# A ring of six decays, half of it in SBUF, in a state-space kernel on eight cores

**Profiler page.** The page is one execution under the profiler, slowest core; times in us unless marked ns, Lnnn a source line. Parts: engine busy times, 40 slices in busy tenths (PEclk is TensorE's granted clock), DMA queues, the critical chain, the costliest instruction groups (busy, mean ns, idle before and its releaser), DMA issues.

```text
span 695.8 us, 6927 instructions; the slowest of 8 cores (688.6 to 695.8 us)
## 1 busy us (share of the span) xinstructions
PE 633.2 (91%) x2094; PEld 352.0 (51%) x2094; DVE 556.7 (80%) x608; ACT 423.5 (61%) x691; POOL 552.7 (79%) x246
## 2 busy tenths in 40 slices
PE   7959899889899988989989989899989999999997
PEld 4424344334344333434434434344567776668877
DVE  2169799799799889979979979999868777558346
ACT  1455845765675584684576567455548786475376
POOL 1179899999999999989999899979269999723056
PEclk7989999999999999999999999999999999997999
DMA  7052373234163240536324514310120000000000
GB/s 188 6 189 97 102 158 93 72 113 145 60 178 129 76 109 25 153 118 155 93 74 112 143 62 124 129 68 1 60 85 9 31 32 0 1 1 0 1 1 9
DMA packets 30517, 55.72 MB, mean 80 GB/s; under 512 B 4752, under 2 KB 6160, under 8 KB 30480
## 3 DMA queue, kind: packets, MB, share of 16 engines
q1 hardware_dynamic: 29616, 54.01, 27.2%
q10 hardware_dynamic: 864, 1.26, 0.6%
HBM read 54.61 MB, written 0.66 MB: 79 GB/s over the span
## 4 chain that ended last, share of the span: by engine, by line
PE 24%; POOL 8%; DVE 8%; ACT 6%; issue 4%; POOLq 0%; DVEq 0%; ACTq 0%
POOL f_gl L554 7%; PE m_y_ps L1300 4%; DVE m_h L1534 4%; PE a_kv_ps L832 2%; PE banks L1228 2%; DVE m_pd L1545 2%; PE banks L1266 1%; ACT m_a_ps L1420 1%; ACT f_g L525 1%; PE f_y_ps L446 1%; PE f_y_ps L440 1%; PE banks L1277 1%; ACT f_gh L530 1%; PE f_h_ps L416 1%; PE f_h_ps L414 1%
## 5 line engine op out<-in xcount | busy, mean ns | idle before, releaser
L1636 POOL TENSOR_TENSOR m_bx<-m_u,m_bb 128x1024 f32<-128x1024 f32 (+1 forms) x104 | 295.0, 2866 | 18.4 <-DVE m_u L1506 15.6
L1420 ACT ACTIVATE m_a_ps<-m_delta,m_aneg 128x512 f32<-128x512 f32 x256 | 173.3, 685 | 141.2 <-DVE m_h L1534 140.6
L1300 PE MATMUL m_y_ps<-m_pd,ident 128*128 128x512 f32 x352 | 168.1, 605 | 1.1 <-ACT m_y_ps L1432 1.1
L1534 DVE TENSOR_TENSOR_SCAN m_h<-m_a_ps,m_bx 128x512 f32<-128x512 f32 x128 | 147.7, 1207 | 24.7 <-ACT m_a_ps L1420 19.3
L1534 DVE TENSOR_TENSOR_SCAN m_h<-m_a_ps,m_carry,m_bx 128x512 f32<-128x512 f32 x128 | 155.3, 1265 | 14.2 <-POOL m_bx L1636 14.2
L554 POOL TENSOR_TENSOR f_gl<-f_g,f_gh 128x1024 fp32r<-128x1024 f32 (+1 forms) x48 | 105.3, 2209 | 23.4 <-ACT f_gh L530 22.9
L1300 PEld LDWEIGHTS m_y_ps<-m_pd,ident 128*128 128x128 f32 x352 | 68.3, 196 | 82.8 <-issue 74.1
L1646 POOL TENSOR_TENSOR m_pq<-m_h,m_cc 128x1024 f32<-128x1024 f32 x40 | 94.4, 2361 | 17.0 <-DVE m_h L1534 17.0
L1545 DVE TENSOR_TENSOR m_pd<-m_h,m_c_ps 128x1024 f32<-128x1024 f32 x88 | 106.1, 1206 | 1.9 <-PE m_c_ps L1313 0.6
L1313 PE MATMUL m_c_ps<-m_bc,m_bc_sel 128*128 128x512 f32 x88 | 54.6, 621 | 36.7 <-DVE m_pd L1545 36.0
L1300 PE MATMUL m_y_ps<-m_pq,ident 128*128 128x512 f32 x160 | 75.2, 592 | 0.0
(11 more groups left out here) (221 smaller groups left out, 898.3 us busy)
## 6 DMA issues: line engine op xcount, KB each, us to landing
m_bb<-rows SPq DMA_DIRECT2D x128, 256.0 KB, 4.0
m_cc<-rows SPq DMA_DIRECT2D x40, 256.0 KB, 4.8
f_w<-in_ew SPq DMA_DIRECT2D x8, 512.0 KB, 3.7
m_cw<-in_cw SPq DMA_DIRECT2D x3, 512.0 KB, 7.2
m_wp<-in_wp SPq DMA_DIRECT2D x3, 386.5 KB, 6.7
a_w<-in_aw SPq DMA_DIRECT2D x1, 538.0 KB, 3.4
x<-in_x SPq DMA_DIRECT2D x2, 256.0 KB, 6.3
m_cw<-in_cw ACTq DMA_DIRECT2D x1, 512.0 KB, 8.1
```

Of the source, the lines that this page charges most:

```text
L1300: mm = pe.matmul(y_ps[:, h, :], k.ident[:], p[:, h, :], start=False, stop=(at == STATES), skip_group_check=True)
L1420: act.activation(a_ps[:, i % A_BANKS, :], m.delta[:, kk % CHUNKS, h, :], ACT.Exp, scale=m.aneg[:, h * STATES + n:h * STATES + n + 1]).then ...
L1534: dve.tensor_tensor_scan(m.h[:, g % H_RING, h, :], a_ps[:, (HALVES * g + h) % A_BANKS, :], m.bx[:, g % BX_RING, h, :], 0.0 if first else m ...
L1636: pool.tensor_tensor(m.bx[:, slot:slot + w], u, bb, ALU.mult).then_inc(s.bx, 1)
```

**Starting point.**

| what | value |
|---|---|
| median of 3 runs | 698.62 us (698.0 to 700.44) |
| the profiled execution | 697.6 us |
| its span on the slowest core | 695.8 us |
| PE busy | 633.2 us (91%) |
| DVE busy | 556.7 us (80%) |
| POOL busy | 552.7 us (79%) |
| ACT busy | 423.5 us (61%) |
| 256 scans (line 1534) | 147.7 + 155.3 us |
| 256 decays (line 1420) | 173.3 us |
| 104 GpSimd products for bx (line 1636) | 295.0 us |

**Computes.**

```python
deltaA = jnp.exp(delta[..., None] * A)                # the "decay", 256 channels x 16 states
BX = (delta * xc)[..., None] * Bm[:, :, None, :]
_, hs = jax.lax.associative_scan(combine, (deltaA, BX), axis=1)   # h = deltaA * h_before + BX
y = jnp.einsum('bldn,bln->bld', hs, Cm) + D[i] * xc
out = jnp.einsum('bld,ed->ble', y * _silu(z), W_out[i])
x = x + out
```

```python
x = x + _L0_attn_a_ref(_layernorm(x), ...)   # the state-space layers
x = x + _L0_ffn_ref(_layernorm(x), ...)      # 8 experts, top 2
x = x + _L0_attn_b_ref(_layernorm(x), ...)   # attention by random features, 16 heads
x = x + _L0_ffn_ref(_layernorm(x), ...)
```

**Modification.** The ring of decays grows from three slots to six: slots 0 to 2 are the PSUM slots of before, slots 3 to 5 are a new SBUF tile `m.a_sb`. ScalarE waits for the scan six halves earlier instead of three, and its order of work over the 16 states is written anew; the last state values (`carry`) are copied four states late instead of two. TensorE's two z projections stand side by side. In the attention stage the loop over units runs more unread matmuls.

```diff
+A_RING = 6
-CARRY_WRAP = 2
+CARRY_WRAP = 4
 PE_ORDER = (
...
-    (), (("conv", 1, 1), "c", ("conv", 0, 0), ("conv", 0, 1)), (4, ("z", 1), 3, ("z", 0)), (("bc",), "c", 5, "c"),
+    (), (("conv", 1, 1), "c", ("conv", 0, 0), ("conv", 0, 1)), (4, ("z", 1), ("z", 0), 3), (("bc",), "c", 5, "c"),
...
 ACT_ORDER = (
-    ("a0", "a1"), ("carry", "a0", "carry", "a1"), (("lay",), "carry", "a0", "a1", ("residual",), ("skip",)),
-    ("a0", "carry", ("sq",), "a1"), ("a0", "carry", ("rstd",), "a1"), ("a0", "carry", "a1"), ("a0", "a1"),
-    ("a0", "a1"), ("carry", "a0", "carry", "a1", ("xc", 1), ("xc", 0), ("z", 1), ("z", 0)),
-    ("a0", "carry", "carry", "a1"),
-    ("a0", ("parts",), "a1"), ("a0", "carry", ("bc",), "a1"), ("a0", "a1"),
-    (("softplus",), "a0", "carry", "a1"), ("carry", "a0", "a1", "carry"), ("a0", "a1", "carry", "carry"))
+    (("lay",), "a0", "carry", "a1"), ("a0", "carry", "a1"), ("a0", "carry", "a1"), ("a0", "carry", "a1", ("skip",)),
+    ("a0", "carry", "a1", ("residual",), ("sq",)), ("a0", "carry", "a1", ("rstd",)), ("a0", "carry", "a1"),
+    ("a0", "carry", "a1"), ("a0", "carry", "a1"), ("a0", "carry", "a1"),
+    ("a0", "carry", ("xc", 1), ("xc", 0), ("z", 1), ("z", 0), "a1"), ("a0", "carry", "a1"),
+    ("a0", ("parts",), "carry", "a1"), ("a0", "carry", ("bc",), "a1"), ("a0", "carry", "a1"),
+    (("softplus",), "a0", "carry", "a1"))
-EARLY_ACT = {5: "square", 8: "weights0", 10: "weights1", 12: "tokens", 14: "exp"}
+EARLY_ACT = {7: "square", 9: "weights0", 11: "weights1", 14: "tokens", 15: "exp"}
...
-        if u > OWN_X_AT:
-            busy(pe, f, a.ps[0][:], 1)
+        if u >= OWN_NORMS_AT:
+            busy(pe, f, a.ps[0][:], 2 if OWN_NORMS_AT < u < OWN_X_AT else 1)
...
+def decay_slot(m, a_ps, i):
+
+    slot = i % A_RING
+    return a_ps[:, slot, :] if slot < A_BANKS else m.a_sb[:, slot - A_BANKS, :]
...
         i = HALVES * g + h
-        wait(act, s.h, i - A_BANKS + 1)
-        act.activation(a_ps[:, i % A_BANKS, :], m.delta[:, kk % CHUNKS, h, :], ACT.Exp,
+        wait(act, s.h, i - A_RING + 1)
+        act.activation(decay_slot(m, a_ps, i), m.delta[:, kk % CHUNKS, h, :], ACT.Exp,
...
-        dve.tensor_tensor_scan(m.h[:, g % H_RING, h, :], a_ps[:, (HALVES * g + h) % A_BANKS, :], m.bx[:, g % BX_RING, h, :],
+        dve.tensor_tensor_scan(m.h[:, g % H_RING, h, :], decay_slot(m, a_ps, HALVES * g + h), m.bx[:, g % BX_RING, h, :],
...
+        m.a_sb = mb("a_sb", [P, A_RING - A_BANKS, T])
```

**After the run.** Change in run time: +18.8%.

The changed kernel took 829.96 us (median of 4 runs, 829.03 to 845.74) beside 698.31 us for the kernel before in the same session (698.1 us over all the runs of it in this study): a ratio of 1.188, 95% interval 1.184 to 1.191. In the longest run, 845.74 us, the cores of one die had a lower granted clock (0.86 to 0.89 beside 0.91 to 0.92); all ratios here leave such runs out, while the medians and the ranges of runs keep them. The profiled execution has a span of 827.2 us, 131.4 us more than before.

The account below looks back on a forecast made before the run. GpSimd's work and SBUF scans, one after the other, were taken to bound each chunk: 72.4 to 73.7 us in place of 57, 123 to 134 us more over 8 chunks, plus a little; 835 us predicted, range 808 to 872.

Parts of the forecast that it names:

- scans shut out by GpSimd's reads: State-space chunks: a scan with two SBUF inputs and a GpSimd product exclude each other; 15.4 to 16.7 us more per chunk.
- The size: Per chunk, 52.6 to 53.9 us of GpSimd work plus 19.8 us of scans: at least 72.4 to 73.7 us, not 57.
- the boundary stops would vanish in the loss: VectorE's chunk-boundary stops, 38.9 us in all: the deeper ring could save some 20 us, a saving that vanishes in the waits.
- a rival: Scans do not exclude GpSimd as the add does; boundary stops shrink, about 684 us; faster by over 0.3% had chance 0.07.
- the z order and the unread matmuls: TensorE's z projection order and the added unread matmuls: worth a microsecond at most.
- TensorE's clock: In the chunks TensorE, busy only some 52 of 73 us, may be granted a lower clock, which adds a little.

**Why the prediction was right.**

**The main cause, scans shut out by GpSimd's reads, held.** The forecast was that a scan with both inputs in SBUF and a GpSimd product exclude each other. In the changed kernel such scans took 2.63 and 2.45 us in the mean where those with a decay in PSUM took 1.26 and 1.20, with nearly the same minima (1.25 and 1.19 us): 162.3 us more over 127 scans. 91 of the 127 had waited, and each of these ended 1.08 or 1.09 us after the end of a GpSimd product. With GpSimd's products replaced by memsets, which only write, the medians went back to 1.26 and 1.20 us and the kernel took 683.04 us; the 8 scans that still waited each did so for an instruction of GpSimd that still read SBUF. With a single slot of the old ring of three moved to SBUF, and no other change, it took 803.6 us beside 698.1. The Trainium skill, "SBUF — State Buffer", section "Who interferes with whom", says that a VectorE instruction with two SBUF inputs contends with a GpSimd instruction that reads SBUF and not with one that only writes it. The traces agree on both halves: a mean of 2.63 us beside products, a median of 1.26 us beside memsets.

**The size held.** The forecast added 16 scans of 1.24 us to GpSimd's 53 to 54 us per chunk, for 72.4 to 73.7 us. The scans of the changed kernel span 584.3 us from first to last start, 73.0 per chunk, where those of before span 451.5; the forecast of 835 us met 829.96. The sum is a floor, and it came true here because the two kinds of work packed almost without a gap: 413.6 us of GpSimd's products before (295.6 + 94.4 + 16.5 + 7.1) and 156.4 us of SBUF scans make 570 of 584 us. A part of the match is luck: the forecast took the GpSimd time of a full chunk for all eight, though the last chunk had only 44.3 us, and so came to 579 to 590 us, which happened to cover the 14 us of gaps. With one slot in three moved, the same sum gives 518 us and the stage took 548, while VectorE also kept 35 us of stops at the chunk boundaries. So the floor should not be used alone when neither engine is full.

**That the boundary stops would vanish in the loss held too.** VectorE waited 38.9 us for bx and decays before and 6.8 us after. Counted on VectorE, from the first scan to the end of the stage, busy time grew by 162.6 us (416.0 to 578.6) and idle time fell by 30.5 us (39.5 to 9.0), net 132.1 us. The forecast named a rival, a gain to 684 us if scans were not shut out by products; they were. The changed kernel with memsets took 683.04 us, but that is no test of the rival's number: GpSimd's work was also made shorter there, and VectorE waited 13.5 us for TensorE in place of the stops.

**What was taken too small.** The forecast gave the z order and the unread matmuls a microsecond at most. A stretch of attention became 4.1 us shorter, for TensorE stayed at a granted clock of 1.00 there where it had been at 0.50 to 0.52 for most of 10 us; all that comes behind the state-space scans became 1.3 us shorter on the slowest core and 2.6 us in the median of the cores. In all kernels together, the clock fell in this stretch on 29 of 32 cores without the added unread matmuls and on none of 16 with them; no run changed them alone, so that they kept it up is likely and not shown. ScalarE's new order was given no term of its own; with the ring of six but the old order, carries and attention units the kernel took 843.46 us, some 13 more than the full change, and the traces put 10.4 of them in the state-space stage. These two gains lie under the loss and moved the forecast by less than its range.

**TensorE's clock was a small matter.** Its granted mean fell from 0.960 to 0.917 on the profiled core, and its matmuls for the sums over the states went from 605 to 637 ns in the mean, but VectorE waited for TensorE only 2.9 us in the stage.

**What to carry to other kernels.**

Before a buffer is moved from PSUM to SBUF to get more slots, look at who reads it: if it makes the second SBUF input of a VectorE instruction, and GpSimd reads SBUF most of the time, both pay. Take GpSimd's product time plus the time of those VectorE instructions as a floor of the stage. Where VectorE keeps gaps, as with one slot of three moved, the floor of 518 us was far below the 548 us measured, and the stage before plus the measured waits of the scans came close: 451.5 + 101.5 = 553 us. That wait (1.2 us per scan there) is an outcome of this kernel's products of 2.36 and 4.54 us and is known only from the run. The sign in a profile is a group with the same minimum as its twin from PSUM and a median far above it; the test is whether its long members all end the same time after the end of a GpSimd instruction.

**What the runs showed that I had not expected.**

- Two scans back to back do not hold GpSimd off: in 36 of 37 cases the waiting product went in between, so the second scan can wait for a whole product (3.31 us for a scan of 1.26).
- The mean wait hardly depends on how many scans are affected: 1.28 us each with 127 of them (162.3 / 127) and 1.19 us with 85 (101.5 / 85). So a third of the scans in SBUF loses nearly two thirds of what half of them lose in the scans. In the kernel's time it is more, 105.5 us against 131.7, for the full change also removes stops and shortens attention.
- GpSimd's loss was the smaller side: its bx products grew by 52 us (from 295.0 to 347.0), while VectorE's scans grew by 162. A product met by a scan waits about 1 us for it, but a scan may meet a product of 4.5 us.
